# Slot attention on 64x64 tiles of TensorE, with one copy moved to VectorE and the order of a pass rewritten

### What is the reference?

```
s = clip(x @ Ws, -32, 32)
z = cumlogsumexp(s);  g = exp(z_before - z);  p = exp(s - z)
hk = hk * g_t + k_t p_t^T;   ok_t = (q_t / 8) . hk          # scan over the tokens
pv = softmax(ok)                                            # over the 64 slots
hv = hv * g_t + p_t v_t^T;   ov_t = pv_t . hv               # scan over the tokens
o = ov * rsqrt(mean(ov^2) + 1e-5) * norm_weight * silu(x @ Wg);   y = o @ Wo
```

### Which lines change?

The scores of a tile's two sequences are no longer computed as one 128x128 product. Each sequence has its own 64x64 product, whose result lies on the 64 partitions of that sequence (`half[s]`) and is 64 columns wide; `at_head` puts head 0 in the first bank of the tile and head 1 in the second. A and B, their masks and the two VectorE masks are half as large, `make_ok` and `make_o` multiply each sequence's 64 rows apart, and each of the four groups has 16 matmuls in place of 8. `keep_qk` is split: VectorE copies q (`keep_q`), ScalarE k (`keep_k`). The order is rewritten on all three engines: `project_s` of the next pass comes ahead of `make_y`, `turn_pz` ahead of `project_qk`, both halves of the gate ahead of `turn_o`; ScalarE copies pz before k; VectorE clips before it adds y. One more constant is loaded.

```diff
+        half = [slice(s * SEQ, (s + 1) * SEQ) for s in range(2)]
+        at_head = lambda h, t: slice(h * BLK + t * M, h * BLK + (t + 1) * M)
...
-                    act.copy(qT[:, :], qk[:, 0:BLK])
-                    act.copy(kT[:, :], qk[:, BLK:2 * BLK]).then_inc(z["qk_kept"], 1)
+                    act.copy(kT[:, :], qk[:, BLK:2 * BLK]).then_inc(z["k_kept"], 1)
...
+                def keep_q(m):
+                    dve.wait_ge(z["qk_made"], m + 1)
+                    if m:
+                        dve.wait_ge(z["a_made"], m)
+                    dve.tensor_copy(qT[:, :], qk[:, 0:BLK]).then_inc(z["q_kept"], 1)
...
-                    dve.tensor_tensor(B[:, :, :], w8(vb[:, :], P), rows(tri[:, :], PROBS), ALU.mult).then_inc(z["b_ready"], 1)
+                    dve.tensor_tensor(head_rows(B[:, :, :]), of_head(vb[:, :]), every(upto), ALU.mult).then_inc(z["b_ready"], 1)
...
-                    dve.tensor_tensor(A[:, :, :], w8(qk[:, :], P), rows(qmask[:, :], PROBS), ALU.mult).then_inc(z["a_ready"], 1)
+                    dve.tensor_tensor(head_rows(A[:, :, :]), of_head(qk[:, :]), every(qmask), ALU.mult).then_inc(z["a_ready"], 1)
...
-                            last = pe.matmul(vb[:, j * P:(j + 1) * P], esT[n % 2][r, c], pzT[r, t, :], start=True, stop=True)
+                            for s in range(2):
+                                last = pe.matmul(vb[half[s], at_head(h, t)], esT[n % 2][half[h], t * P + s * SEQ:t * P + (s + 1) * SEQ],
+                                                 pzT[half[h], t, half[s]], start=True, stop=True)
...
-                            last = pe.matmul(qk[:, j * P:(j + 1) * P], kT[r, c], qT[r, c], start=True, stop=True)
+                            for s in range(2):
+                                c = slice(t * P + s * SEQ, t * P + (s + 1) * SEQ)
+                                last = pe.matmul(qk[half[s], at_head(h, t)], kT[half[h], c], qT[half[h], c], start=True, stop=True)
...
-                            last = pe.matmul(b2[:, j * M:(j + 1) * M], A[:, h * TPB + t, :], es[:, t, h * M:(h + 1) * M],
-                                             start=True, stop=True)
+                            for r in half:
+                                last = pe.matmul(b2[r, j * M:(j + 1) * M], A[r, h * TPB + t, :], es[r, t, h * M:(h + 1) * M],
+                                                 start=True, stop=True)
...
-                        last = pe.matmul(og[:, j * DV:(j + 1) * DV], B[:, j, :], v[:, j % TPB, (j // TPB) * DV:(j // TPB + 1) * DV],
-                                         start=True, stop=True)
+                        for r in half:
+                            last = pe.matmul(og[r, j * DV:(j + 1) * DV], B[r, j, :], v[r, j % TPB, (j // TPB) * DV:(j // TPB + 1) * DV],
+                                             start=True, stop=True)
```

More of the change, by code:

```diff
@@ L2261, in slot_attention @@
         w, wo = pair("w", [P, KC, 7 * P]), pair("wo", [P, 2, D])
-        tri, qmask, gain = st.sb("tri", [P, P]), st.sb("qmask", [P, P]), st.sb("gain", [P, 1])
+        tri, upto, qmask, gain = st.sb("tri", [P, P]), st.sb("upto", [P, M]), st.sb("qmask", [P, M]), st.sb("gain", [P, 1])
         qT, kT, esT = st.sb("qT", [P, BLK]), st.sb("kT", [P, BLK]), pair("esT", [P, BLK])
@@ L2265, in slot_attention @@
         v, gate = st.sb("v", [P, TPB, 2 * DV]), st.sb("gate", [P, TPB, 2 * DV])
-        A, B = st.sb("A", [P, PROBS, P]), st.sb("B", [P, PROBS, P])
+        A, B = st.sb("A", [P, PROBS, M]), st.sb("B", [P, PROBS, M])
         rz, ok = st.sb("rz", [P, PROBS, M]), st.sb("ok", [P, PROBS, M])
@@ L2272, in slot_attention @@
         b2, b3 = st.ps("b2", [P, BLK]), st.ps("b3", [P, BLK])
-        names = ("w_here0", "w_here1", "wo_here0", "wo_here1", "wo_scaled", "const_here", "s_made", "qk_made", "qk_kept", "clipped",
+        names = ("w_here0", "w_here1", "wo_here0", "wo_here1", "wo_scaled", "const_here", "s_made", "qk_made", "q_kept", "k_kept", "clipped",
                  "es_ready", "es_turned", "es_kept", "pz_ready", "pz_turned", "pz_kept", "b_made", "b_ready", "a_made", "a_ready",
@@ L2278, in slot_attention @@
         w8 = lambda ap, n: ap.rearrange("p (j n) -> p j n", n=n)
+        half = [slice(s * SEQ, (s + 1) * SEQ) for s in range(2)]
+        of_head = lambda ap: ap.rearrange("p (h x) -> p h x", h=2)[:, :, 0:TPB * M].rearrange("p h (t m) -> p h t m", m=M)
+        head_rows = lambda ap: ap.rearrange("p (h t) m -> p h t m", h=2)
+        at_head = lambda h, t: slice(h * BLK + t * M, h * BLK + (t + 1) * M)
         is_pass = lambda n: 0 <= n < PASSES
@@ L2293, in _ @@
                 fetch(0)
-                for to, src in ((tri[:, :], d["causal_T"]), (qmask[:, :], d["causal_T_scaled"]), (gain[:, :], d["a2_gain_col"])):
+                for to, src in ((tri[:, :], d["causal_T"]), (upto[:, :], d["upto64"]), (qmask[:, :], d["upto64_scaled"]),
+                                (gain[:, :], d["a2_gain_col"])):
                     sp.dma_start(to, src).then_inc(z["const_here"], 16)
@@ L2300, in _ @@
             def _(pool):
-                pool.wait_ge(z["const_here"], 48)
+                pool.wait_ge(z["const_here"], 64)
                 for hp in range(HP):
@@ L2310, in exp_s, with keep_k @@
                     act.activation(esT[m % 2][:, :], esT[m % 2][:, :], ACT.Exp).then_inc(z["es_ready"], 1)
-                def keep_qk(m):
+                def keep_k(m):
                     act.wait_ge(z["qk_made"], m + 1)
@@ L2354, in _ @@
                         exp_s(new)
-                        keep_qk(new)
+                    if is_pass(old):
+                        keep_pz(old)
+                    if is_pass(new):
+                        keep_k(new)
                         keep_es(new)
                     if is_pass(old):
-                        keep_pz(old)
                         square_o(old)
@@ L2375, in clip @@
                     dve.tensor_scalar(esT[m % 2][:, :], b2[:, :], CLAMP, -CLAMP, ALU.min, ALU.max).then_inc(z["clipped"], 1)
+                def keep_q(m):
[3 more added lines that the diff above has]
+                    dve.tensor_copy(qT[:, :], qk[:, 0:BLK]).then_inc(z["q_kept"], 1)
+                every = lambda mask: mask[:, :].rearrange("p (h t m) -> p h t m", h=1, t=1).to_broadcast([P, 2, TPB, M])
                 def mask_B(n):
                     dve.wait_ge(z["b_made"], n + 1)
-                    dve.tensor_tensor(B[:, :, :], w8(vb[:, :], P), rows(tri[:, :], PROBS), ALU.mult).then_inc(z["b_ready"], 1)
+                    dve.tensor_tensor(head_rows(B[:, :, :]), of_head(vb[:, :]), every(upto), ALU.mult).then_inc(z["b_ready"], 1)
                 def mask_A(m):
                     dve.wait_ge(z["a_made"], m + 1)
-                    dve.tensor_tensor(A[:, :, :], w8(qk[:, :], P), rows(qmask[:, :], PROBS), ALU.mult).then_inc(z["a_ready"], 1)
+                    dve.tensor_tensor(head_rows(A[:, :, :]), of_head(qk[:, :]), every(qmask), ALU.mult).then_inc(z["a_ready"], 1)
                 def invert_z(m, part):
@@ L2427, in add_y @@
                     dve.tensor_tensor(y, y, w8(vb[:, :], D), ALU.add).then_inc(z["y_added"], 1)
-                dve.wait_ge(z["const_here"], 48)
+                dve.wait_ge(z["const_here"], 64)
                 for k in range(PASSES + 1):
                     new, old = k, k - 1
+                    if is_pass(new):
+                        clip(new)
                     if is_pass(old - 1):
@@ L2434, in _ @@
                     if is_pass(new):
-                        clip(new)
+                        keep_q(new)
                     if is_pass(old):
@@ L2494, in make_B @@
                     for t in range(TPB):
[L2495 removed]
                         for h in range(2):
[L2497 to L2498 removed]
+                            for s in range(2):
+                                last = pe.matmul(vb[half[s], at_head(h, t)], esT[n % 2][half[h], t * P + s * SEQ:t * P + (s + 1) * SEQ],
+                                                 pzT[half[h], t, half[s]], start=True, stop=True)
                     last.then_inc(z["b_made"], 1)
                 def make_A(m):
[L2502 removed]
+                    pe.wait_ge(z["q_kept"], m + 1)
+                    pe.wait_ge(z["k_kept"], m + 1)
                     for t in range(TPB):
[L2504 removed]
                         for h in range(2):
[L2506 to L2507 removed]
+                            for s in range(2):
+                                c = slice(t * P + s * SEQ, t * P + (s + 1) * SEQ)
+                                last = pe.matmul(qk[half[s], at_head(h, t)], kT[half[h], c], qT[half[h], c], start=True, stop=True)
                     last.then_inc(z["a_made"], 1)
@@ L2576, in make_y @@
                     last.then_inc(z["y_made"], 1)
-                pe.wait_ge(z["const_here"], 48)
+                pe.wait_ge(z["const_here"], 64)
+                project_s(0)
                 for k in range(PASSES + 1):
                     new, old = k, k - 1
-                    if is_pass(new):
```

(10 more changed lines are left out.)

### What did one profiled run look like?

One profiled execution on the slowest core, in us unless ns is written; L12 is line 12 of the kernel. 1 busy time (PEld: TensorE's weight loads), 2 busy tenths in 40 slices (PEclk: granted clock), 3 DMA queues, 4 the chain that ended last, 5 costly groups with the idle time before them and its releaser, 6 DMA issues. The chain is left out here.

```text
span 5437.1 us, 83864 instructions
## 1 busy us (share of the span) xinstructions
PE 4926.6 (91%) x33656; PEld 3229.1 (59%) x33656; DVE 3136.7 (58%) x5643; ACT 2016.4 (37%) x2748; POOL 861.6 (16%) x1240
## 2 busy tenths in 40 slices
PE   8359998699999999998988999996999998899899
PEld 5135554466666666666556777775555554555555
DVE  7862224788888888874534666666322225666433
ACT  3211111565566566553224545543111111333311
POOL 3210000253443534432200000000000001100000
PEclk7569998799999999998789999997999998799899
DMA  2114442122212122121100000000344441000143
GB/s 62 29 43 126 126 126 82 47 54 56 54 50 63 42 59 54 47 53 32 39 21 19 18 10 10 18 1 14 117 128 128 126 126 42 29 25 29 39 130 119
DMA packets 386062, 324.99 MB, mean 60 GB/s; under 512 B 238643, under 2 KB 281273, under 8 KB 384623
## 3 DMA queue, kind: packets, MB, share of 16 engines
q1 hardware_dynamic: 385678, 319.64, 20.3%
HBM read 284.54 MB, written 30.63 MB: 58 GB/s over the span
## 5 line engine op out<-in xcount | busy, mean ns | idle before, releaser
L673 DVE TENSOR_TENSOR f_act_g<-f_act_g,f_pu 128x512 f32<-128x512 f32 x288 | 197.9, 687 | 1036.3 <-ACT f_act_g L607 1036.3
L607 ACT ACTIVATE f_act_g<-f_pg 128x512 f32<-128x512 f32 x288 | 171.8, 597 | 1289.7 <-PE f_pu L555 1289.7
L2970 DVE SCALAR_TENSOR_TENSOR g_y<-a_f,a_cw,g_y 128x504 f32<-128x504 f32 x714 | 490.3, 728 | 215.2 <-ACT g_y L2831 209.9
L572 PE MATMUL f_py<-f_w_out,f_hidden 128*128 128x256 f32 x2304 | 550.1, 382 | 18.9 <-DVE f_hidden L678 18.9
L572 PEld LDWEIGHTS f_py<-f_w_out,f_hidden 128*128 128x128 f32 x2304 | 440.5, 191 | 201.6 <-issue 155.8
L555 PE MATMUL f_pg<-g_xT,f_w_in 128*128 128x512 f32 x1152 | 549.0, 599 | 0.0
L555 PE MATMUL f_pu<-g_xT,f_w_in 128*128 128x512 f32 x1152 | 543.1, 594 | 0.0
L3133 PE MATMUL a_f<-g_xT,a_w 128*128 128x512 f32 x952 | 447.8, 614 | 22.5 <-DVE g_y L2970 16.8
L555 PEld LDWEIGHTS f_pu<-g_xT,f_w_in 128*128 128x128 f32 x1152 | 220.0, 191 | 277.9 <-issue 277.9
L3133 PEld LDWEIGHTS a_f<-g_xT,a_w 128*128 128x128 f32 x952 | 181.0, 196 | 234.6 <-issue 224.7
L555 PEld LDWEIGHTS f_pg<-g_xT,f_w_in 128*128 128x128 f32 x1152 | 221.3, 193 | 156.9 <-issue 142.2
(11 more groups left out here) (500 smaller groups left out, 8890.1 us busy)
## 6 DMA issues: line engine op xcount, KB each, us to landing
f_w_in<-in_f_in_w SPq DMA_DIRECT2D x288, 256.0 KB, 2.9
f_w_out<-in_f_out_w SPq DMA_DIRECT2D x288, 128.0 KB, 2.0
f_scale<-f_comb SPq DMA_DIRECT2D x280, 128.0 KB, 3.0
f_scale<-f_comb SPq DMA_DIRECT2D x76, 256.0 KB, 3.3
a_c_row<-c_rows SPq DMA_DIRECT2D x128, 128.0 KB, 3.0
a_w<-in_a_w SPq DMA_DIRECT2D x16, 512.0 KB, 3.9
n_blocks<-a_N SPq DMA_DIRECT2D x256, 32.0 KB, 1.7
a_Nd<-n_blocks SPq DMA_DIRECT2D x64, 128.0 KB, 2.2
```

The source lines that it names most:

```text
L572: last = pe.matmul(py[b % 2][:, t, :], hidden[u][:, t * P:(t + 1) * P], w_out[v][:, :], start=(j == 0 and t % 2 == 0), stop=(j == FT - 1), ...
L673: dve.tensor_tensor(act_g[u][:, :], act_g[u][:, :], pu[u][:, :], ALU.mult).then_inc(gated, 1)
L2970: last = dve.scalar_tensor_tensor(out, v3(front(n, j)[:, :], SEQ)[:, :, 0:SEQ - back_by], cw[(n // NBLK) % 2][:, j, TAPS - 1 - back_by:TAP ...
```

### How long did it take before?

| what | value |
|---|---|
| runs | 5437.58, 5441.25 and 5456.38 us, median 5441.25 |
| profiled execution, first to last instruction | 5437.1 us |
| slot attention, first matmul to last | 2902.2 to 3724.7 us |
| one of its passes in the steady state | 25.21 us |
| TensorE busy over the span | 91% |

### Did it help?

Run time went down by 1.3%.

The changed kernel takes 5364.4 us, the median of 4 runs (5361.3 to 5381.3), against 5440.3 for the kernel before in 4 runs (5437.6 to 5456.4). The ratio is 0.9866, 95% interval 0.9848 to 0.9885, so the change makes the kernel faster, by 1.3%. The forecast was 5362. The profiled execution has a span of 5362.3 us, where the earlier trace rows had 5437.1.

The account below looks back on a forecast made before the run. TensorE, busy 730.6 of 770 us, was taken as the bound. New slots of 22.27 us plus waits of 0.45 and 0.05 make a pass 22.77 for 25.21, times 31 saves 76 us: 5362 us, range 5347 to 5400.

Parts of the forecast that it names:

- Scores: `make_B` and `make_A`: four 64x64 tiles work at once, 1.05 us for both against 1.98 before.
- The wait for q: At `make_A`, for VectorE's copy of q: 0.05 us a pass.
- a floor on the whole array: Rival at the score groups: about 25 ns per matmul, 1.6 us for 64 records, 5378; chance 0.18 shared with pairs.
- Two at a time: Rival: score tiles overlap only in pairs, `make_B` and `make_A` take 2.1 us, time 5394; chance 0.18 shared with a floor.
- `make_ok`, `make_o`: Two-tile groups: `make_ok` 1.08 us for 1.73 before, `make_o` 1.78, no gain.
- the collision in one bank: Rival: writes to a bank's halves take turns, `make_o` 3.6 and `make_ok` 1.9 us, 5440 to 5447; chance 0.06.
- Changes of mode: Ways into 64x64 groups, at `turn_es` and `make_z`: 0.09 us each, giving 0.53 and 0.95.
- The wait for pz: At `make_B`, for ScalarE's copy of pz: the 1.27 us goes, with at least 1 us to spare.
- What is late next: At `turn_pz`, for the softmax that hangs on `turn_o`: 6.49 us against 6.04 of work, a 0.45 wait each pass.
- q, and the edits costed at nothing: VectorE: q's copy has 0.1 to 0.2 us slack, masks are covered, scaling of o has 1.25 slack before `turn_o`.

Follow-up runs that it names:

- the kernels of the tiles with the old copies: 64x64 tiles, both copies on ScalarE: in the earlier kernel's order 5413.9 us; gate halves ahead of `turn_o` 5437.2; also `project_s` ahead of `make_y` 5403.6.
- The other walk: Changed kernel with `make_B` walking one head's rows then the other's, `make_A` one sequence's columns then the other's: 5386.9 us, ratio 0.9893.
- The kernel with the order alone: New order and split copies, but scores, masks and products on 128x128 as in the kernel before: 5417.3 us, ratio 0.9962.
- the kernel of the tiles alone: 64x64 tiles, half masks and products of the changed kernel in the earlier kernel's order, both copies on ScalarE: 5413.9 us, ratio 0.995.
- the best kernel: Changed kernel with `turn_pz` between the projections of q and of k: 5359.5 us, ratio 0.9845.
- the last kernel of the tiles: Tiles in the old order, plus both gate halves ahead of `turn_o` and next pass's `project_s` ahead of `make_y`: one execution, 5403.6 us.

### Why was the prediction right?

The forecast saved 76 us over the 31 intervals. The stage shows 71.5, as 30 x 2.28 = 68.4, 2.8 in the first interval and 0.3 at the ends. The span is shorter by 5437.1 - 5362.3 = 74.8. That the sum comes so near is part luck: the stage began 6.8 us sooner (2895.4 for 2902.2, behind identical code) and what follows it took 3.4 longer. Neither lies in code that was changed; the last section has what the traces show of it.

**Scores.** Right in the sum, 1.09 for a forecast of 1.05 and 0.05 of wait, but by two errors that cancel. The wait for q is not there: the first record of `make_A` follows the last of `make_B` without idle time, and the kernels of the tiles with the old copies, where q and k are there before `make_B` starts, show the same 1.09. So the records themselves take 0.04 more than the forecast and the wait nothing. The seventeen-column row L1949 was the right neighbour: 64 records take 1.05 there and 1.09 here, with almost four times the columns. The Trainium skill, TensorEngine Tiling (Array Packing), section Instruction Overhead, gives about 60 cycles a matmul; the trace disagrees with it as a floor on the whole array, 1.09 / 64 = 17 ns a record, as long as neighbours go to different tiles. Two at a time falls as the rule for this walk. The other walk shows where its truth lies: 1.66 when the program offers only two tiles in a row.

**`make_ok`, `make_o`.** Right, 1.03 and 1.80, and the collision in one bank falls: both groups write two halves of a bank in turn, and `make_o` at 128 columns would have taken 3.6. `make_ok` is 0.05 shorter than L3143 in the earlier trace rows, whose slot begins with a change of mode that `make_ok`, behind `make_o`, does not have.

**Changes of mode.** The 0.09 was right in size, and the account of where it falls was incomplete. I put 0.09 on `turn_es` (0.53, as measured), but took half of `project_s`, 0.86, as the base for `make_z`, although have 0.97 for `make_z` itself. That 0.97 already held a way back out of `make_A`'s 64*128 tiles, and the new way in comes on top. The kernel with the order alone has `make_z` at 0.963 in the same place, the changed one 1.056: 0.093. The trace shows on which side it lies: from the first record of `make_z` to its second are 0.53 us in both, from the second to `make_o` 0.43 and 0.52. The way back into `project_v` adds 0.05. These two, 0.11 and 0.05, are the mis-sized terms. Three smaller errors nearly cancel (`turn_pz` 0.05 longer behind its wait, `make_o` 0.02 longer, `make_ok` 0.05 shorter), so that 22.93 - 22.77 = 0.16 is left.

**The wait for pz.** Right. pz's copy ends at 3307.48 + 0.57 = 3308.05 and `make_B` starts at 3310.22, so 2.2 us are spare, where I had said at least 1. ScalarE's timeline:

```profile
3307.48 0.57 ACT L2329 COPY a_pzT<-a_b 128x512 f32<-128x512 f32 x1
3309.89 0.59 ACT L2321 COPY a_kT<-a_qk 128x512 f32<-128x512 f32 x1 [1.84 <-PE a_qk L2474]
```

One thing I had left open: whether the move of `turn_pz` or that of the copy removes the wait. Of the 1.34 that went at `turn_es`, 1.29 come back when the copy alone is put last again; that the move of `turn_pz` is needed as well is not shown.

**What is late next.** Right to 0.01: 3.90 for `make_y` with the wait. The chain from `turn_o`'s start to TensorE is the 6.49 of the forecast, since `turn_o` stood at 3322.20 - 22.93 = 3299.27 in the pass before and `turn_pz` starts at 3305.76. The kernel with `turn_pz` between the projections removed the wait and gave 0.50 back.

**q, and the edits costed at nothing.** VectorE's timeline:

```profile
3309.89 0.69 DVE L2387 COPY a_qT<-a_qk 128x512 f32<-128x512 f32 x1 [2.46 <-PE a_qk L2474]
3310.98 0.69 DVE L2393 TENSOR_TENSOR a_B<-a_vb,a_upto 128x512 f32<-128x512 f32 x1 [0.40 <-PE a_vb L2513]
3311.59 0.68 DVE L2397 TENSOR_TENSOR a_A<-a_qk,a_qmask 128x512 f32<-128x512 f32 x1
...
3319.75 1.22 DVE L2421 TENSOR_TENSOR a_o<-a_o,a_stat 128x1024 f32<-128x1024 f32 x1
```

q's copy ends at 3310.58, 0.16 ahead of `make_A` (forecast 0.1 to 0.2). The masks, 0.69 each, end at 3312.27, 0.10 ahead of `make_o` (3312.37): covered, but barely. The scaling of o ends at 3320.97, 1.23 ahead of `turn_o` (forecast 1.25). What that spare time is worth the kernel of the tiles alone shows, which had lost it.

### What carries over to other kernels?

A group that is made shorter on the engine that sets the pace brings forward every wait behind it: before it is changed, list for each of its successors what it needs and when that is ready, and move other work of that engine into the gaps (the tiles kept 0.84 of 1.44 us in the old order, and all of it in the new). The small matmuls on quarters of the array ran four at a time when neighbours in the program used different tiles (1.09 us against 1.66); walk over the tiles in the innermost loops. When two groups share a copying engine, the order of its copies can be worth more than the place of the matmuls that feed them (1.29 us a pass here, against 0.05 for the early `turn_pz` without it).

### What was not expected of the hardware?

**A record on a tile cost about the same for 17 and for 64 columns.** Per tile, 16 records took 1.05 us at 17 columns and 1.09 at 64, that is 66 and 68 ns each; `make_ok` on two tiles 1.03 / 16 = 64 ns. At 128 columns `make_o` took 1.80 / 16 = 112 ns. These slots hold the changes of mode; inside a group the records of one tile start 58 ns apart at 17 columns (L1949) and at 64 (`make_B`, `make_ok`), 109 at 128 (`make_o`) and 216 at 256 (L1924). The last two are about 0.85 ns a column, by which 64 columns would take 54 ns, an estimate. So 64 columns on a 64x64 tile lie near the width from which more columns cost time; no width between 64 and 128 was measured.

**The code ahead of the stage ran unevenly.** It is the same in all these kernels, yet the stage began at 2890.2 us in the profile of the two-tile walk, 2895.4 in the changed kernel's, 2902.2 before and 2920.1 in the last kernel of the tiles. That is more than the 13.9 us by which the best kernel's stage is shorter. The clock goes with it: ahead of the stage the granted clock was at the lower of its two levels (1.2 and 2.4 GHz) for 513 us in the earliest of these, 523 in the changed kernel's, 548 before and 588 in the latest, and the same 19449 records kept TensorE busy for 2563 us in the earliest and 2600 in the latest. In the ten profiles the start of the stage follows that time with a correlation of 0.96. In the stage itself the granted clock was 1.00 throughout the windows shown. Whole runs of one kernel scatter too (before: 5437.6 to 5456.4), probably for the same reason, which one profile for each kernel can't show. Why the share of the lower level differs from run to run stays open.
